# A four-layer block on one core: when x is normalised, in what order the search steps run, and which engine splits the small weights

## The chip, the cores and the metric

The kernel runs on one core of a Trainium2 chip. The metric is the device time of one execution in microseconds (us). The engines are TensorE (PE: matmuls and transposes; PEld is its weight load), VectorE (DVE), ScalarE (ACT), GpSimd (POOL) and SyncE (SP), which here only issues DMAs. Each engine runs its own list of instructions in order; engines wait for one another on semaphores.

## The reference

`x` is 8 batches x 256 channels x 1024, `ctx` has the same shape. Four layers are added to x one after the other, each on a layer-normed x:

```python
x = x + xattn0(layernorm(x), ctx, conv_w, gamma, beta)
x = x + ffn0(layernorm(x), A, B, Wr, br)              # 8 experts of rank 16, soft router
x = x + xattn1(layernorm(x), ctx)                     # softmax attention over ctx
x = x + ffn1(layernorm(x), W_base, b_base, W_router, A_stack, B_stack)   # 1024x1024 plus top-2 of 8 experts
```

The change lies in the first layer:

```python
_, topk_idx = top_k(moveaxis(ctx, 1, 2), 154)   # per column: the 154 largest of 256 channels of ctx
crucial = mask * x;  sub = (1 - mask) * x
c_max, c_avg = max(crucial), mean(crucial);  s_max, s_avg = max(sub), mean(sub)   # over channels
A1 = sigmoid(relu(batchnorm(conv7(c_max, c_avg))));  A2 = the same of (s_max, s_avg)
return crucial * A1 + sub * A2
```

The batch norm takes its mean and variance over all batches, so nothing of x can be gated until all 8 batches have been through.

## The kernel before

The program has two stages. `phase_channels` computes the mask and the two gates for all batches; it also turns and splits the small weights. `phase_stream` then streams x in 16 tiles of 128 rows through the four layers. A barrier stands between them.

In the first stage a batch of `ctx` is turned by TensorE (`turn_keys`, L411), copied by ScalarE to `keys` (L276), and the 154th largest key of every column is found by search: four passes of ScalarE count the keys above a level (`count_pass`, L266), and after each VectorE corrects the level (`steer_by`, L550 to L575, some ten instructions on 128x8). A fifth pass is VectorE's own (`last_pass`). `put_away` (L589) then pushes the keys above the level out of the way into `shut`; `nearest` (L594, MAX8) takes the eight largest of the rest, and `end_key` picks the exact key. TensorE sums a flag over the partitions (`prove`, L446), and `settle` (L609) reads it back and writes the mask, with a slow path behind a branch for the case that the search went wrong.

Meanwhile x of the batch is loaded, its statistics are taken on ScalarE, GpSimd normalises it (`normalise`, L364, writes `xn`), TensorE turns it into `x_ps` (`turn_x`, L432) and sums its rows (`sum_x`, L440). `features` on VectorE takes the maxima of mask * x (L644, which also writes `cruc`) and of the rest (L652). GpSimd's `gather` (L369 to L375) folds `cruc` to sums.

The batches overlap by hand: VectorE's step b does nearest, end_key and settle of batch b-2, the first and second steer of b, the third and fourth of b-1, the features of b-2, last_pass and put_away of b-1. TensorE's step b is prove(b-2), the sums and turns of keys b+1, turn_x(b-1), sum_x(b-1); so prove(b) stands behind turn_x(b) and sum_x(b) in its list. Each order is fixed by the code; nothing plans it.

Six weight matrices (A, the router and B of each of the two expert layers) go through the same engines in batches 0 and 1: SyncE loads them one by one into two halves of `cruc`, TensorE turns them (L400), ScalarE writes the high half in f16 (L257), VectorE the remainder (L536).

Of the kernel before, what the change touches and what calls it, by code (L numbers as in the profile page):

```python
# [13 lines left out]
P = 128  # L14
# [9 lines left out]
H = 8  # L24
# [58 lines left out]
def phase_channels(nc, sb, ps, sem, sems, env):  # L83
# [10 lines left out]
    with scope:  # L94
# [7 lines left out]
        w_in = [cruc[:, 4 * s:4 * s + 4, :].rearrange("p u c -> p (u c)") for s in range(2)]  # L102
# [12 lines left out]
        count = sb("count", [P, DC], F32, scope)  # L115
        level = sb("level", [P, DC], F32, scope)
# [43 lines left out]
        w_loaded, w_turned = sems("w_loaded"), sems("w_turned")  # L160
# [11 lines left out]
        crucial_done, split, folding, folded = (  # L172
            sem(n) for n in ("crucial_done", "split", "folding", "folded"))
        maps_clear, taps_in, last_summed = sem("maps_clear"), sem("taps_in"), sem("last_summed")
# [13 lines left out]
        items = []  # L188
        for i, (a, w, bm) in enumerate(((env["A0"], env["Wr0"], env["B0"]), (env["A1"], env["Wr1"], env["B1"]))):
            items.append((a.rearrange("h r d -> (h r) d"), HR, P, into_down(i, 0, HR), None))  # L190
            items.append((w, H, H, into_down(i, HR, WA), None))
            items.append((bm.rearrange("h (c p) r -> p c h r", p=P), P, P, into_up(i), "up"))
        arrived, per_slot = [], [0, 0]
        for n, item in enumerate(items):
            per_slot[n % 2] += 16 * (DC if item[4] == "up" else 1)
            arrived.append(per_slot[n % 2])
        N_ITEMS = len(items)
        AFTER_PASS = {(0, 0): (0,), (0, 1): (1,), (0, 2): (2,), (0, 3): (3,), (1, 0): (4,), (1, 1): (5,)}
# [7 lines left out]
        def _(sp):  # L206
            def load_weights(n):
                src, rows, _, _, kind = items[n]
                s = n % 2
                if n >= 2:  # L210
                    sp.wait_ge(w_turned[s], n // 2)
                if kind == "up":
                    for c in range(DC):
                        sp.dma_start(w_in[s][:, c * P:(c + 1) * P].rearrange("p (h r) -> p h r", h=H),
                                     src[:, c]).then_inc(w_loaded[s], 16)
                else:
                    sp.dma_start(w_in[s][0:rows, :], src).then_inc(w_loaded[s], 16)
# [14 lines left out]
            load_weights(0)  # L232
            sp.dma_start(taps[:, :], env["conv_w"].rearrange("a c t -> (a c t)").partition_broadcast(P)).then_inc(taps_in, 16)
            load_weights(1)
            load_keys(1)
# [5 lines left out]
            for n in range(2, N_ITEMS):  # L241
                load_weights(n)
# [6 lines left out]
        def _(act):  # L249
            act.dma_start(c_in[0][0][:, :], ctx_in[0, 0:P, :]).then_inc(c_loaded[0][0], 16)  # L250

            def hi_parts(n):
                _, _, cols, dest, _ = items[n]
                act.wait_ge(w_turned[n % 2], n // 2 + 1)
                for half in range(2):
                    src = w_ps[n % 2][:, half * HALF:(half + 1) * HALF].rearrange("p (c n) -> p c n", c=4)[:, :, 0:cols]
                    last = act.activation(dest("hi", half), src, ACT.Copy, scale=WS)  # L257
                last.then_inc(w_hi, 1)
# [41 lines left out]
            def step(b):  # L300
                passes = ((b, 0), (b - 1, 2), (b, 1), (b - 1, 3))
                for place, (c, i) in enumerate(passes):
# [3 lines left out]
                    for n in AFTER_PASS.get((b, place), ()):  # L306
                        hi_parts(n)
# [9 lines left out]
            copy_keys(0, range(4))  # L317
            for b in range(B + 1):
                step(b)
# [11 lines left out]
        def _(pool):  # L331
# [58 lines left out]
        def _(pe):  # L390
            pe.wait_ge(const_ready, 14)

            def turn_weights(n):
                _, rows, cols, _, _ = items[n]
                s = n % 2
                pe.wait_ge(w_loaded[s], arrived[n])
                if n >= 2:
                    pe.wait_ge(w_split, n - 1)
                for c in range(DC):
                    last = pe.transpose(w_ps[s][:, c * P:c * P + cols], w_in[s][0:rows, c * P:(c + 1) * P],  # L400
                                        ident[0:rows, 0:rows])
                last.then_inc(w_turned[s], 1)
# [45 lines left out]
            def step(b):  # L448
# [5 lines left out]
                if b == 0:  # L454
                    for n in range(0, 4):
                        turn_weights(n)
                if b == 1:
                    for n in range(4, N_ITEMS):
                        turn_weights(n)
                    pe.wait_ge(w_split, N_ITEMS)  # L460
# [8 lines left out]
            sum_keys(0)  # L469
# [7 lines left out]
            pe.wait_ge(chain, 2 * TAPS)  # L477
# [13 lines left out]
        def _(dve):  # L491
# [22 lines left out]
            dve.wait_ge(taps_in, 16)  # L514
            dve.wait_ge(const_ready, 14)
            for ch in range(2):
                for t in range(TAPS):
# [3 lines left out]
                    else:  # L521
                        link(dve.scalar_tensor_tensor(band[ch][:, :], wide[:, t:t + 384], w, band[ch][:, :],
                                                      ALU.mult, ALU.add))
            dve.memset(maps[:, :, :, :, :].rearrange("p a b c d -> p (a b c d)"), 0.0).then_inc(maps_clear, 1)

# [5 lines left out]
            def lo_parts(n):  # L531
                _, _, cols, dest, _ = items[n]
                dve.wait_ge(w_hi, n + 1)
                for half in range(2):
                    src = w_ps[n % 2][:, half * HALF:(half + 1) * HALF].rearrange("p (c n) -> p c n", c=4)[:, :, 0:cols]
# [848 lines left out]
```

## Time and profile before

| | |
|---|---|
| time, median of 3 runs | 783.65 us (783.48 to 786.47) |
| the profiled execution | 784.37 us, its span 782.6 us |
| busy in the span | PE 609.3 us, DVE 584.0, ACT 359.5, POOL 183.1 |
| granted TensorE clock, mean | 0.801 of full speed |
| first stage | 0 to 296 us |

The page cuts the span into 40 slices of 19.6 us; each digit is a tenth of the slice. In the first 15 slices DVE is the busiest engine and the granted clock is at half; from slice 21 on PE is at nine tenths at full clock.

```profile
PE   6543777566725523666599999999999999999997
DVE  5213898999889974776878888888888878867542
ACT  2558976977974225633423532533335323223100
POOL 1010314303413300031231242142412421424110
PEclk9555555555555555778799999999999999999999
```

Where a reader wants to know what an engine waited for, the bracket at a row's end names it: [12.13 <-PE x_ps L400] is 12.13 us idle, ended by what PE wrote to x_ps at line 400.

### The profile page before, as it was taken

The page shows a single profiled execution, that of the slowest core. Times are in us where ns is not written, and L with a number is a line of the kernel's source. Part 1 is how long each engine was busy: PE and PEld are TensorE (multiplying, and loading weights), DVE is VectorE, ACT ScalarE, POOL GpSimd, SP SyncE. Part 2 cuts the span into 40 slices and gives each one's busy share as a digit, 9 for nine tenths or more (in the row PEclk, how much of TensorE's full clock was granted, in tenths as well). Part 3 has the DMA queues.
Part 4 walks back from the last instruction along what each step waited for, and adds up shares of the span by engine and source line. Part 5 has one row for each costly group of instructions (what it writes and reads, how often), then busy time and mean ns, then how long its engine had stood idle before and what let it go on. Part 6 is the DMA issues. An engine that isn't in the chain of part 4 may idle for free.

```text
span 782.6 us, 12343 instructions
## 1 busy us (share of the span) xinstructions
PE 609.3 (78%) x3922; PEld 452.2 (58%) x3922; DVE 584.0 (75%) x1624; ACT 359.5 (46%) x1001; POOL 183.1 (23%) x216
## 2 busy tenths in 40 slices
PE   6543777566725523666599999999999999999997
PEld 5543777565625523554466666666666666666643
DVE  5213898999889974776878888888888878867542
ACT  2558976977974225633423532533335323223100
POOL 1010314303413300031231242142412421424110
PEclk9555555555555555778799999999999999999999
DMA  5380022202100007313002021120220200200001
GB/s 217 57 241 1 28 81 108 85 26 108 54 2 0 1 1 268 108 53 110 0 30 80 28 81 54 54 93 15 81 80 28 79 28 29 82 0 29 28 28 54
DMA packets 30409, 49.49 MB, mean 63 GB/s; under 512 B 18688, under 2 KB 18688, under 8 KB 30352
## 3 DMA queue, kind: packets, MB, share of 16 engines
q1 hardware_dynamic: 30208, 48.32, 18.3%
q10 hardware_dynamic: 144, 0.52, 0.2%
q8 instruction: 22, 0.36, 0.2%
q14 instruction: 35, 0.29, 0.1%
HBM read 40.45 MB, written 8.39 MB: 62 GB/s over the span
## 4 chain that ended last, share of the span: by engine, by line
PE 48%; DVE 8%; issue 3%; ACT 2%; POOL 1%; DVEq 0%; POOLq 0%
PE bank L758 28%; PE q_small L758 5%; PE turned_ps L810 5%; PE f_small L758 2%; PE turned_ps L1016 2%; PE turned_ps L1010 2%; PE l_small L758 2%; DVE resid L1191 1%; DVE nq_st L788 1%; DVE resid L1277 1%; DVE nl_st L788 1%; ACT gate L1120 1%; DVE nq_lo L820 1%; DVE nf_lo L820 1%; ACT base_hi L1127 1%
## 5 line engine op out<-in xcount | busy, mean ns | idle before, releaser
L266 ACT ACTIVATE compared<-keys,lower 128x256 bf16<-128x256 f32 x256 | 126.0, 495 | 40.2 <-DVE lower L542 25.6
L758 PE MATMUL bank<-base_hi,nf_hi 128*128 128x512 f16 x256 | 97.1, 379 | 0.9 <-DVE resid L1191 0.9
L758 PE MATMUL bank<-base_lo,nf_hi 128*128 128x512 f16 x256 | 97.0, 379 | 0.0
L758 PE MATMUL bank<-base_hi,nf_lo 128*128 128x512 f16 x256 | 97.0, 379 | 0.0
L421 PE MATMUL aim_ps<-ones,c_in 128*128 128x1 f32 x256 | 53.0, 341 | 10.9 <-issue 10.3
L421 PEld LDWEIGHTS aim_ps<-ones,c_in 128*128 128x128 f32 x256 | 52.8, 318 | 11.6 <-issue 11.6
L1191 DVE SCALAR_TENSOR_TENSOR resid<-bank,resid 128x512 f32<-128x512 f32 (+1 forms) x64 | 42.4, 688 | 17.5 <-PE bank L758 17.5
L432 PE MATMUL x_ps<-ident,xn 128*128 128x128 f32 x128 | 28.3, 413 | 33.0 <-DVE maps L652 33.0
L1120 ACT ACTIVATE gate<-mask,coef,dcoef 128x128 f32<-128x128 uint8 (+1 forms) x128 | 50.8, 483 | 3.7 <-PE turned_ps L1016 2.9
L411 PE MATMUL c_ps<-ident,c_in 128*128 128x128 f32 x128 | 31.1, 426 | 23.5 <-ACT keys L276 23.5
L266 ACT ACTIVATION_READ_ACCUMULATOR compared<-keys,lower 128x1 f32 x256 | 48.1, 188 | 0.0
L816 ACT ACTIVATE nq_hi<-turned_ps 128x1024 f16<-128x1024 f32 x16 | 16.4, 1023 | 69.1 <-PE turned_ps L810 69.1
L432 PEld LDWEIGHTS x_ps<-ident,xn 128*128 128x128 f32 x128 | 25.8, 223 | 35.0 <-issue 27.3
L796 POOL TENSOR_SCALAR nf_ve<-nf_mv 128x1 f32<-128x1 f32 x16 | 3.5, 219 | 181.1 <-issue 118.1
L758 PE MATMUL bank<-ctx_parts,e_hi 128*128 128x512 f16 x128 | 41.0, 404 | 5.3 <-DVE e_lo L1262 5.3
L364 POOL TENSOR_SCALAR xn<-x_in,rstd_x,shift 128x1024 f32<-128x1024 f32 x16 | 19.0, 1195 | 106.1 <-DVE maps L644 106.0
L758 PE MATMUL q_small<-ctx_parts,nq_hi 128*128 128x256 f16 x256 | 42.8, 273 | 0.0
L758 PEld LDWEIGHTS bank<-base_hi,nf_lo 128*128 128x128 f16 x256 | 25.0, 98 | 30.2
L981 POOL TENSOR_TENSOR resid<-resid,bias_bc 128x1024 f32<-128x1024 f32 (+1 forms) x16 | 37.8, 2359 | 20.2 <-DVE nf_xn L803 20.2
L411 PEld LDWEIGHTS c_ps<-ident,c_in 128*128 128x128 f32 x128 | 26.5, 234 | 26.7 <-ACT keys L276 14.4
L440 PEld LDWEIGHTS sums_ps<-ones,xn 128*128 128x128 f32 x256 | 41.2, 255 | 0.0
L440 PE MATMUL sums_ps<-ones,xn 128*128 128x1 f32 x256 | 40.4, 292 | 0.0
(216 smaller groups left out, 1641.0 us busy)
## 6 DMA issues: line engine op xcount, KB each, us to landing
x_in<-in_x_dram SPq DMA_DIRECT2D x16, 512.0 KB, 4.2
resid<-in_x_dram SPq DMA_DIRECT2D x16, 512.0 KB, 4.1
q_c_in<-in_ctx_dram SPq DMA_DIRECT2D x16, 512.0 KB, 3.3
out_dram<-resid SPq DMA_DIRECT2D x16, 512.0 KB, 2.9
c_in<-in_ctx_dram SPq DMA_DIRECT2D x15, 512.0 KB, 6.5
b_in<-in_L_ffn_W_base_dram SPq DMA_DIRECT2D x8, 512.0 KB, 4.6
c_in<-in_ctx_dram ACTq DMA_DIRECT2D x1, 512.0 KB, 4.8
cruc<-in_L_ffn_A_dram SPq DMA_DIRECT2D x1, 512.0 KB
```

Source lines behind the costliest of these rows:

```text
L266: last = act.activation(compared[b % 2][:, u, :], keys[b % 3][:, u, :], ACT.Sign, bias=lower[b % 3][:, u:u + 1], accum_out=signs[b % 3][:, ...
L364: pool.tensor_scalar(xn[h][:, :], x_in[b % 2][h][:, :], rstd_x[:, n:n + 1], shift[:, h:h + 1], ALU.mult, ALU.add).then_inc(x_normed, 1)
L411: last = pe.transpose(c_ps[:, at:at + P], c_in[b % 2][h][:, c * P:(c + 1) * P], ident[:, :])
L421: last = pe.matmul(mom_ps[b % 2][:, c:c + 1], c_in[b % 2][h][:, c * P:(c + 1) * P], ones[:, 0:1], start=(h == 0), stop=(h == CH - 1))
L432: last = pe.transpose(x_ps[:, u, h * P:(h + 1) * P], xn[h][:, u * P:(u + 1) * P], ident[:, :])
L440: last = pe.matmul(sum_ps[:, DC * b + c:DC * b + c + 1], xn[h][:, c * P:(c + 1) * P], ones[:, 0:1], start=(h == 0), stop=(h == CH - 1))
L758: last = pe.matmul(acc, w, m, start=(first and n == 0), stop=(final and n == len(pairs) - 1))
L810: last = pe.transpose(self.turned_ps[:, c * P:(c + 1) * P], self.xn[:, c * P:(c + 1) * P], self.ident[:, :])
L816: act.activation(self.hi[s][:, :], self.turned_ps[:, :], ACT.Copy).then_inc(self.hi_ready, 1)
L981: pool.tensor_tensor(r, r, bias_bc[:, :], ALU.add).then_inc(f_biased, 1)
L1120: last = act.activation(gate[:, c, :], mask[:, batch, c, half * P:(half + 1) * P], ACT.Identity, bias=coef[:, 1, bass.ds(n, 1)], scale=dco ...
L1191: dve.scalar_tensor_tensor(r, acc[:, :], scale, r, ALU.mult, ALU.add).then_inc(added, 1)
```

## The change

Six things change, all in the first stage.

- **x is normalised later.** `normalise(b)` waited until the first maximum of batch b-1 was written (`crucial_done`); it now waits until `put_away(b)` has written `shut` (`shut_ready`), that is one step later, at the start of the step that takes the features of b.
- **The maxima are no longer cut in two.** VectorE did the eight crucial maxima, then the second steer, then the eight others. Now all sixteen come before the second steer.
- **Weights**: all six have a buffer of their own in `cruc`, `xn` and `shut`, which are idle at first; SyncE issues four early, ScalarE issues the two B matrices (16 DMAs) right after its first copies of keys. VectorE now makes both halves (`split_weights`); ScalarE's part is gone. Their order is A0, Wr0, A1, Wr1, B0, B1.
- **Row means of batch 0** are taken by VectorE from the copied keys; TensorE's sums for it are gone, so its first turns come at once.
- **The bands** of the convolution (two times seven instructions) move from the very start into step 0, around the second steer.
- SyncE loads batch 1's keys ahead of the weights.

```diff
-        w_in = [cruc[:, 4 * s:4 * s + 4, :].rearrange("p u c -> p (u c)") for s in range(2)]
+        w_in = [cruc_half[0], xn[0], cruc_half[1], xn[1], shut_half[0], shut_half[1]]
...
+            def load_ups():
+                for n in (4, 5):
+                    src = items[n][0]
+                    for c in range(DC):
+                        act.dma_start(w_in[n][:, c * P:(c + 1) * P].rearrange("p (h r) -> p h r", h=H),
+                                      src[:, c]).then_inc(w_loaded[n], 16)
...
             copy_keys(0, range(4))
+            load_ups()
             for b in range(B + 1):
                 step(b)
...
                 if b >= 1:
                     pool.wait_ge(x_turned, 4 * b)
                     pool.wait_ge(x_summed, b)
-                    pool.wait_ge(crucial_done, DC * (b - 1) + 1)
+                else:
+                    pool.wait_ge(w_turned, 4)
+                pool.wait_ge(shut_ready, b + 1)
...
-            sum_keys(0)
+            for h in range(CH):
+                pe.wait_ge(c_loaded[0][h], 16)
             turn_keys(0, range(4))
...
+            for n in range(4):
+                dve.wait_ge(keys_copied, n + 1)
+                last = dve.tensor_reduce(row_sum[:, 2 * n:2 * n + 2], keys[0][:, 2 * n:2 * n + 2, :], AX_X, ALU.add)
+            link(last)
...
                 for half in range(2):
-                    src = w_ps[n % 2][:, half * HALF:(half + 1) * HALF].rearrange("p (c n) -> p c n", c=4)[:, :, 0:cols]
-                    last = dve.scalar_tensor_tensor(dest("lo", half), src, WS, dest("hi", half), ALU.mult, ALU.subtract)
+                    last = dve.tensor_scalar(dest("hi", half), src[half], WS, None, ALU.mult)
+                link(last)
+                for half in range(2):
+                    last = dve.scalar_tensor_tensor(dest("lo", half), src[half], WS, dest("hi", half), ALU.mult, ALU.subtract)
                 last.then_inc(w_split, 1)
...
-                link(dve.scalar_tensor_tensor(shut[:, :, :], above[:, :, :], -FAR_BELOW, keys[b % 3][:, :, :], ALU.mult,
-                                              ALU.add))
+                dve.scalar_tensor_tensor(shut[:, :, :], above[:, :, :], -FAR_BELOW, keys[b % 3][:, :, :], ALU.mult,
+                                         ALU.add).then_inc(shut_ready, 1)
+                dve.wait_ge(shut_ready, b + 1)
...
-                    work_left = features(q)
-                    for _ in range(8):
-                        next(work_left)
+                    features(q)
+                if b == 0:
+                    make_band(0)
                 if real(b):
                     steer_by(b, 1)
-                for n in AFTER_PASS.get((b, 2), ()) + AFTER_PASS.get((b, 3), ()):
-                    lo_parts(n)
-                for _ in work_left or ():
-                    pass
+                weights(2)
+                if b == 0:
+                    make_band(1)
```

GpSimd's list for batch 1's x and batch 0's sums, before:

```order
L364 TENSOR_SCALAR xn<-x_in,rstd_x,shift 128x1024 [waits x_summed,crucial_done,x_turned,x_shift]
L364 TENSOR_SCALAR xn<-x_in,rstd_x,shift 128x1024
L369 TENSOR_TENSOR fold<-cruc 128x1024 [waits crucial_done]
L371 TENSOR_TENSOR fold<-fold 128x8x64 [waits folding]
L373 TENSOR_TENSOR fold<-fold 128x8x32 [waits folding]
L375 TENSOR_TENSOR part_sums<-fold 128x128 [waits folding]
```

And in the changed kernel:

```order
L353 TENSOR_SCALAR xn<-x_in,rstd_x,shift 128x1024 [waits x_summed,shut_ready,x_turned,x_shift]
L353 TENSOR_SCALAR xn<-x_in,rstd_x,shift 128x1024
L358 TENSOR_TENSOR fold<-cruc 128x1024 [waits crucial_done]
L360 TENSOR_TENSOR fold<-fold 128x8x64 [waits folding]
L362 TENSOR_TENSOR fold<-fold 128x8x32 [waits folding]
L364 TENSOR_TENSOR part_sums<-fold 128x128 [waits folding]
```

The list is the same; the wait of the first instruction is on VectorE's put_away, no longer on a maximum.

TensorE's list around batch 0's x, which reads what GpSimd wrote, in the changed kernel (`n_good` is the flag that `settle` waits for):

```order
L420 MATMUL x_ps<-ident,xn 128x128 [waits x_normed]
L420 MATMUL x_ps<-ident,xn 128x128 x15
L428 MATMUL sums_ps<-ones,xn 128x1 x16
L434 MATMUL sums_ps<-n_good,ones 128x1 [waits proof]
L409 MATMUL aim_ps<-ones,c_in 128x1 [waits aimed0,c_loaded11,c_loaded10]
```

Apart from the line numbers these rows stand so in the kernel before too; nothing moved here.

ScalarE's list at the start of the changed kernel (`shut` is the buffer the B matrices land in):

```order
L264 ACTIVATE keys<-c_ps 128x512 [waits c_turned] x4
L245 DMA shut<-in_L_ffn_B_dram 128x8x16 x8
L245 DMA shut<-in_L_ffn_B_stack_dram 128x8x16 x8
L254 ACTIVATE compared,signs<-keys,lower 128x256 [waits aimed0,keys_copied]
L254 ACTIVATE compared,signs<-keys,lower 128x256 x7
```

Before, the copies and the first count stood next to each other; sixteen DMA issues now stand between them.

## Rows read from the trace of the kernel before

**Rows 1.** Busy time by stage: stretch, its length, each engine busy (instructions), clock, DMA.
```profile
82.20:284.90 202.70, 119.76 (x605) 115.01 (x604) 189.18 (x753) 144.13 (x506) 57.44 (x63) 0.53 0.13 48
296.00:782.60 486.60, 441.42 (x3072) 292.60 (x3072) 361.36 (x752) 169.31 (x353) 118.22 (x128) 0.95 0.17 61
```

**Rows 2.** Timeline of VectorE, batch 1: start us, length us, line, operation.
```profile
108.42 2.28 DVE L589 SCALAR_TENSOR_TENSOR shut<-above,keys 128x2048 f32<-128x2048 bf16 x1
110.74 2.71 DVE L594 MAX8 near<-shut 128x8 f32<-128x256 f32 x8
115.36 0.14 DVE L609 TENSOR_SCALAR failed<-sums_ps 1x1 int32<-1x1 f32 x1
```

**Rows 3.** Timeline of GpSimd, batch 2's x and batch 1's sums.
```profile
121.48 2.37 POOL L364 TENSOR_SCALAR xn<-x_in,rstd_x,shift 128x1024 f32<-128x1024 f32 x2 [16.49 <-DVE maps L644]
123.82 2.35 POOL L369 TENSOR_TENSOR fold<-cruc 128x1024 f32<-128x1024 f32 x1
```

**Rows 4.** Timeline of TensorE around the turning of x, two batches.
```profile
133.54 3.78 PE L440 MATMUL sums_ps<-ones,xn 128*128 128x1 f32 x32
...
241.12 3.65 PE L432 MATMUL x_ps<-ident,xn 128*128 128x128 f32 x16 [15.24 <-DVE maps L652]
244.56 6.83 PE L440 MATMUL sums_ps<-ones,xn 128*128 128x1 f32 x32
253.67 0.59 PE L446 MATMUL sums_ps<-n_good,ones 128*128 128x1 f32 x2 [2.29 <-DVE steps_down L602]
```

**Rows 5.** Timeline of VectorE: batch 6, the flag read back.
```profile
247.95 2.29 DVE L589 SCALAR_TENSOR_TENSOR shut<-above,keys 128x2048 f32<-128x2048 bf16 x1
254.37 0.14 DVE L609 TENSOR_SCALAR failed<-sums_ps 1x1 int32<-1x1 f32 x1 [0.38 <-PE sums_ps L446]
```

**Rows 6.** The same columns as rows 1, over the short sums.
```profile
133.60:137.30 3.70, 3.70 (x33) 3.63 (x32) 3.55 (x19) 0.00 (x0) 0.00 (x0) 0.96 0.00 0
```

**Rows 7.** Groups by line, first 350 us: busy, mean ns, then idle before.
```profile
L440 PE MATMUL sums_ps<-ones,xn 128*128 128x1 f32 x256 | 40.4, 292 | 0.0
L522 DVE SCALAR_TENSOR_TENSOR band<-wide,taps,band 128x384 f32<-128x384 f32 x12 | 7.4, 619 | 0.4
L536 DVE SCALAR_TENSOR_TENSOR up_lo<-x_ps,up_hi 128x512 f16<-128x512 f32 x4 | 2.6, 686 | 8.3 <-ACT up_hi L257 8.3
```

**Rows 8.** Timeline of VectorE beside that: one steer, its first and last rows.
```profile
123.59 0.29 DVE L550 TENSOR_SCALAR off<-signs 128x8 f32<-128x8 f32 x1
123.91 2.28 DVE L551 TENSOR_TENSOR far<-off 128x8 f32<-128x8 f32 x1
129.09 0.18 DVE L571 TENSOR_SCALAR gain<-bend,first_gain 128x8 f32<-128x8 f32 x1
```

**Rows 9.** Timeline of VectorE late in the stage: a steer behind both maxima.
```profile
263.74 1.21 DVE L550 TENSOR_SCALAR off<-signs 128x8 f32<-128x8 f32 x1
266.86 0.17 DVE L575 SCALAR_TENSOR_TENSOR level<-lower,go 128x8 f32<-128x8 f32 x1
```

**Rows 10.** Timeline of the first 82 us: ScalarE, then TensorE, then VectorE.
```profile
18.32 0.51 ACT L266 ACTIVATE compared<-keys,lower 128x256 bf16<-128x256 f32 x1
45.63 0.49 ACT L266 ACTIVATE compared<-keys,lower 128x256 bf16<-128x256 f32 x1
61.78 0.28 ACT L257 ACTIVATE down_hi<-x_ps 128x32 f16<-128x32 f32 x2 [12.13 <-PE x_ps L400]
...
7.08 6.97 PE L421 MATMUL aim_ps<-ones,c_in 128*128 128x1 f32 x32
...
22.40 0.17 DVE L550 TENSOR_SCALAR off<-signs 128x8 f32<-128x8 f32 x1 [4.30 <-ACT compared L266]
74.83 0.17 DVE L550 TENSOR_SCALAR off<-signs 128x8 f32<-128x8 f32 x1 [2.22 <-ACT compared L266]
79.95 2.28 DVE L589 SCALAR_TENSOR_TENSOR shut<-above,keys 128x2048 f32<-128x2048 bf16 x1
```

**Rows 11.** DMA issues into the maxima's buffer: ns min/median/max, first and last start.
```profile
L214 SPq DMA_DIRECT2D cruc<-in_L_ffn_B_stack_dram x8: 372/613/996, 38.1 to 42.5; - x8
```

More of the change, by code:

```diff
@@ L101, in phase_channels @@
         fold = sb("fold", [P, DC, C // 2], F32, scope)
-        w_in = [cruc[:, 4 * s:4 * s + 4, :].rearrange("p u c -> p (u c)") for s in range(2)]
+        cruc_half, shut_half = ([t[:, 4 * s:4 * s + 4, :].rearrange("p u c -> p (u c)") for s in range(2)]
+                                for t in (cruc, shut))
+        w_in = [cruc_half[0], xn[0], cruc_half[1], xn[1], shut_half[0], shut_half[1]]
         above = sb("above", [P, DC, C], BF16, scope)
@@ L207, in load_weights @@
             def load_weights(n):
[L208 to L217, printed above, removed]
+                src, rows, _, _, _ = items[n]
+                sp.dma_start(w_in[n][0:rows, :], src).then_inc(w_loaded[n], 16)
             def load_keys(b):
@@ L301, in step @@
                 passes = ((b, 0), (b - 1, 2), (b, 1), (b - 1, 3))
-                for place, (c, i) in enumerate(passes):
+                for c, i in passes:
                     if real(c):
@@ L399, in turn_weights @@
                 for c in range(DC):
-                    last = pe.transpose(w_ps[s][:, c * P:c * P + cols], w_in[s][0:rows, c * P:(c + 1) * P],
+                    last = pe.transpose(w_ps[n % 2][:, c * P:c * P + cols], w_in[n][0:rows, c * P:(c + 1) * P],
                                         ident[0:rows, 0:rows])
-                last.then_inc(w_turned[s], 1)
+                last.then_inc(w_turned, 1)
             def turn_keys(b, groups):
@@ L513, in _, with make_band @@
             dve.tensor_scalar(ms[:, :], scale_ps[:, :], KS * KS / P, None, ALU.mult).then_inc(scale_ms, 1)
-            dve.wait_ge(taps_in, 16)
-            dve.wait_ge(const_ready, 14)
-            for ch in range(2):
+            def make_band(ch):
+                dve.wait_ge(taps_in, 16)
+                dve.wait_ge(const_ready, 14)
                 for t in range(TAPS):
@@ L521, in _ @@
                     else:
-                        link(dve.scalar_tensor_tensor(band[ch][:, :], wide[:, t:t + 384], w, band[ch][:, :],
-                                                      ALU.mult, ALU.add))
+                        ins = dve.scalar_tensor_tensor(band[ch][:, :], wide[:, t:t + 384], w, band[ch][:, :],
+                                                       ALU.mult, ALU.add)
+                        if t < TAPS - 1:
+                            link(ins)
+                        else:
+                            ins.then_inc(banded, 1)
             dve.memset(maps[:, :, :, :, :].rearrange("p a b c d -> p (a b c d)"), 0.0).then_inc(maps_clear, 1)
+            for n in range(4):
+                dve.wait_ge(keys_copied, n + 1)
+                last = dve.tensor_reduce(row_sum[:, 2 * n:2 * n + 2], keys[0][:, 2 * n:2 * n + 2, :], AX_X, ALU.add)
+            link(last)
             dve.wait_ge(scale_root, 1)
@@ L662, in step, with weights @@
                 q, p = b - 2, b - 1
+                def weights(place):
+                    for n in SPLIT_IN.get((b, place), ()):
+                        split_weights(n)
                 if real(q):
```

75 lines of the change are left out of this document (30 added, 45 removed).

## The prediction

> **What bounds the kernel now.** I read the busy times by stage first. From 82 to 285 us VectorE is busy 189.2 of 202.7 us while TensorE has 119.8 and GpSimd 57.4 [rows 1]: there the batches go at VectorE's pace, and the change reorders just that. From 296 us on TensorE is busy 441 of 487 us at 0.95 of its clock, on code that the change leaves alone; I carry those 487 us over as they are. So the question is only when the first stage ends. Next I read VectorE's timeline step by step, with one eye on the engines that it waits for. I count a batch from the end of put_away, here 108.42 + 2.28 = 110.70 [rows 2]. MAX8 follows (2.71 us), then end_key and the first steer, and at 115.36 settle reads back the flag: 4.66 us after put_away's end. It waits for nothing there, since TensorE has been idle: the turns and sums of x were long done, and only the one flag matmul was to come.
>
> **Normalising x later.** This is the largest term. The new wait puts x of batch b behind put_away(b). In TensorE's list, turn_x(b) and sum_x(b) stand ahead of prove(b), and settle(b) waits for prove(b). So the whole path of x now lies between put_away and settle: GpSimd normalises in 2.37 us [rows 3]; TensorE turns, 3.45 us from its first transpose to its first sum (241.12 to 244.56) [rows 4]; the row sums; then the flag matmul, from whose start to VectorE's reading 0.70 us pass (253.67 [rows 4] to 254.37 [rows 5]). The two handovers in front I take at 0.1 us each, as between the flag's end at 254.26 and 254.37. What is unsure is the row sums: 3.78 us in one batch, 6.83 in another [rows 4]. Over the short ones the granted clock was 0.96 [rows 6], that is its upper level of 2.4 GHz, while its mean over the stage is 0.53 [rows 1], near the lower. Over the stage the eight batches took 40.4 us [rows 7], 5.05 each, and I take that mean; the ends are 3.8 and 6.8. I do not take the long one for all, although TensorE will have sat idle ahead of each turn_x, as it had for 15.24 us in the long case.
>
> Sum: 0.1 + 2.4 + 0.1 + 3.45 + 5.05 + 0.7 = 11.8 us from put_away to settle instead of 4.66: 7.1 us more in each of the six batches with a first steer in between. In the last two there is no such steer and settle came after 4.14 us (247.95 + 2.29 to 254.37 [rows 5]); there 7.7 us. In all 6 x 7.1 + 2 x 7.7 = 58 us. With the short sums it is 48, with the long 72. Nothing covers it: behind settle's wait stand in VectorE's list the mask, the third steer, the maxima and all else, and ScalarE's fourth count waits for the third steer. ScalarE itself has slack for that (it is busy 144 of 202.7 us [rows 1]), so it adds no wait of its own.
>
> Does the normalising collide with MAX8 beside it? 2.4 us fit under 2.71. GpSimd's big operations do hold up VectorE elsewhere: a steer's 128x8 multiply took 2.28 us beside the fold of 2.35 us [rows 3, 8]. I take no cost here; the bounds are 0 and 2.4 us a batch, and nothing below zero, since MAX8 and the normalising did not meet before. The Trainium skill (SBUF — State Buffer, Who interferes with whom) says that a VectorE instruction with two inputs in SBUF competes with GpSimd's reads and one with a single such input does not. By that rule the multiply must stall, as it did, and MAX8 must not.
>
> **The maxima in one piece.** Before, the second steer ran beside GpSimd's normalising and folds: it took from 123.59 to 129.27, and the next maxima began there, 5.6 us in all [rows 8]. A batch late in the stage already has the new arrangement, both maxima and then a steer, with only the tail of the folds left beside it: from 263.74 to 267.05 it took 3.3 us [rows 9], and the second steer has one or two short instructions more, so 3.4. Saved: 2.2 us in each of six batches, 13.2 us. The bounds are 1.5 and 4.0 (no stall at all), since the normalising also leaves this place. In the last two steps nothing changes here.
>
> **The start, up to put_away(0).** Before, it ended at 79.95 + 2.28 = 82.2 [rows 10]. Now:
> - TensorE's sums of batch 0 (6.97 us [rows 10]) go. The keys' copies end at 18.3 now, just ahead of the first count, and would end near 11.3. VectorE's means need about 1 us more, which ScalarE's issues cover.
> - But ScalarE issues 16 DMAs before its first count. SyncE's issues of the same kind took 0.61 us in the median and grew from 0.37 to 1.0 [rows 11], 5.4 us for eight. At that pace ScalarE is free at 22.2 instead of 18.3. At 11 us the DMA engines still carry all the large loads that were moved up, which would stretch the issues; were they to drain only behind those, ScalarE would be free near 31. I take 27. The Trainium skill (DMA: Bandwidth & Descriptors, Issuing engines are not separate DMA queues) has the issue as usually small beside the transfer. If it were nil, the count would begin near 13 and the total come out 14 us lower; the rows of the same DMAs on SyncE speak against that.
> - From the first count VectorE's list decides: count 4.1 (18.32 to 22.40 [rows 10]), steer 0.95 (its plain length in the trace), split of A0 (four instructions of 0.69 [rows 7]) 2.7, of the small one 0.6, TensorE's turn of the third and its split 4.3, bands 2 x 4.35 (0.619 each and 0.42 [rows 7]), steer 1.7, aim 0.3: 23.3 us. Batch 1's first count begins at 27 + 23.3 = 50.3 (before 45.63 [rows 10]).
> - From there to put_away(0) took 36.6 us, with 12.13 in which ScalarE waited for a turned weight [rows 10]. That wait leaves ScalarE, but VectorE now waits for the fourth weight behind TensorE's 7 us of key sums, turn of keys and turn: about 10.5 us. Then steers 3.3, two splits 5.4, and from the fourth steer to the end 7.4 (74.83 to 82.23 [rows 10]): 26.6 us.
> So put_away(0) ends at 76.9: 5 us won, between 10 and 1 by ScalarE's issues.
>
> **The sum.** 784.4 (the profiled execution) + 58 - 13.2 - 5.3 = 824; the median shown is 0.7 us below that execution, so about 823.5 us.
>
> **The rivals.**
> 1. *The sums always run at half clock.* The long sums shown came 3.65 us of turns after an idle time of 15.24 us [rows 4]; the changed kernel makes an idle time of some ten us ahead of every turn_x. Against it: the turns ahead of the sums are themselves work, and 40.4 us over eight batches means that more than half were short. Price 8 x 1.8 = 14 us: 838 us.
> 2. *Short sums and quick issues.* Sums of 3.8 us (-10) and ScalarE free at 22 (-5): 808 us.
> 3. *The normalising stalls MAX8* or is stalled by it, by 2.4 us a batch: 843 us.
> 4. *Not slower: the flag comes back in time.* If prove did not stand behind x in TensorE's list, or the path of x took no longer than what VectorE does meanwhile, the two gains would be left: 784.4 - 13.2 - 5.3 = 766 us. The point from which it decides: the gains are 18.5 us over 8 batches, so the flag would have to be back within about 7 us of put_away's end. Normalising and turning alone take 5.9, and the shortest sums seen add 3.8. For it speaks only that each wait before was hidden.
>
> **How the numbers follow.** Forecast 0.56, rival 1 0.18, rival 2 0.16, rival 3 0.05, rival 4 0.05. The range takes in rivals 1 and 2 with a little for the start: 804 to 841. What a measurement of this kernel can tell from no change is about 0.5%, 4 us. Faster by more 0.04, within 0.01, slower by more 0.95.
>
> **What would show it.** In the changed profile: GpSimd's xn beginning 0.1 to 0.2 us after shut's end, beside MAX8; `failed` 10.5 to 13.6 us after shut's end, with a wait of 6 to 9 us put down to the flag's matmul, eight times; the second steer at 3.4 us; a batch about 5 us longer than before; the first count on ScalarE between 22 and 31 us; put_away(0) ending between 72 and 81. I am wrong if `failed` stands within 7 us of shut's end, or if the stage behind 296 us changes its length.

## The result, and the profile after

The changed kernel takes 811.84 us (median of 4 runs, 807.35 to 813.74) against 784.32 us for the kernel before in the same comparison: ratio 1.034, 95% interval 1.029 to 1.039. It is slower by about 27 us. Forecast were 823.5 us with a range of 804 to 841. The profiled execution took 810.1 us, its span 808.2 us.

The busy time by stage, in the columns of [rows 1]: the first line is the batches from the end of put_away(0), the second the code behind the barrier.

```profile
80.30:308.00 227.70, 120.64 (x640) 116.22 (x640) 183.26 (x739) 142.26 (x495) 60.14 (x65) 0.54 0.14 52
322.00:808.20 486.20, 442.08 (x3072) 291.42 (x3072) 364.26 (x752) 169.16 (x353) 116.55 (x128) 0.95 0.17 61
```

The second stage is what it was (442.1 us of TensorE at 0.95; before 441.4 at 0.95). The first stage's last gate operation ends at 321.14 instead of 295.62: that is 25.5 of the 25.7 us that lie between the two profiled executions (784.4 and 810.1). VectorE is no longer busy 93% of the batches' time but 80%. The waits of 80 to 296 us say what it waits for (columns: who waits, for whom, us in all, times, longest):

```profile
POOL xn L353 <- DVE shut L595: 187.1, 8, 31.4
PE x_ps L420 <- POOL xn L353: 101.9, 8, 22.1
DVE failed L616 <- PE sums_ps L434: 27.5, 7, 5.5
```

Read downwards it is the chain that the prediction drew: GpSimd waits for put_away, TensorE for GpSimd, VectorE for TensorE's flag. But 27.5 us, or 31.2 with the eighth wait (3.66 us, behind 296), is much less than the 58 forecast, and the timeline shows why. Batch 2 on VectorE (start us, length us, line, operation, bracket = idle time before it and what ended it), to be held beside [rows 2, 8]:

```profile
139.22 2.28 DVE L595 SCALAR_TENSOR_TENSOR shut<-above,keys 128x2048 f32<-128x2048 bf16 x1
141.54 2.71 DVE L601 MAX8 near<-shut 128x8 f32<-128x256 f32 x8
144.28 2.19 DVE L606 TENSOR_TENSOR steps_down<-near 128x56 f32<-128x56 f32 x1
146.40 0.20 DVE L607 TENSOR_TENSOR pick<-order,rank 128x56 f32<-128x56 f32 x1
146.64 1.19 DVE L609 SCALAR_TENSOR_TENSOR steps_down<-steps_down,pick 128x56 f32<-128x56 f32 x1
148.24 0.34 DVE L556 TENSOR_SCALAR off<-signs 128x8 f32<-128x8 f32 x1
151.79 0.14 DVE L616 TENSOR_SCALAR failed<-sums_ps 1x1 int32<-1x1 f32 x1 [2.39 <-PE sums_ps L434]
161.17 0.17 DVE L556 TENSOR_SCALAR off<-signs 128x8 f32<-128x8 f32 x1
162.79 0.17 DVE L556 TENSOR_SCALAR off<-signs 128x8 f32<-128x8 f32 x1
```

GpSimd and TensorE in the same stretch, beside [rows 3, 4]:

```profile
141.71 2.38 POOL L353 TENSOR_SCALAR xn<-x_in,rstd_x,shift 128x1024 f32<-128x1024 f32 x2 [21.72 <-DVE shut L595]
144.05 2.36 POOL L358 TENSOR_TENSOR fold<-cruc 128x1024 f32<-128x1024 f32 x1
146.48 1.27 POOL L360 TENSOR_TENSOR fold<-fold 128x512 f32<-128x512 f32 x1
...
144.14 3.67 PE L420 MATMUL x_ps<-ident,xn 128*128 128x128 f32 x16 [10.94 <-POOL xn L353]
147.61 3.72 PE L428 MATMUL sums_ps<-ones,xn 128*128 128x1 f32 x32
151.19 0.57 PE L434 MATMUL sums_ps<-n_good,ones 128*128 128x1 f32 x2
```

From put_away's end (141.50) to the flag (151.79) pass 10.29 us instead of 4.66. The eight batches have 10.3 to 10.5 six times and 13.4 twice, 88.8 us in all against 36.2 before: 52.6 us more. Yet VectorE idles only 2.39 us here, since on the way it was already held up. The folds follow the normalising in GpSimd's list, so they moved with it: they now begin at 144.05, beside end_key, whose first subtraction takes 2.19 us instead of 0.22 and whose third instruction 1.19. The wait for the flag covers that. Batch 0, for which no folds of an earlier batch exist, shows the other case: its flag comes after 10.31 us too, and VectorE waits 5.55 of them. And the second steer, which the folds had stretched to 5.6 us [rows 8], now takes 1.6 us (161.17 to 162.79, where the next steer begins), with GpSimd idle beside it. Six times 4.0 and once 1.8 (the last batch's fourth steer) are 26 us given back. 52.6 - 26 - 1.9 (put_away(0) ends at 80.3, before at 82.2) = 25, and 25.5 are seen.

The start, on ScalarE, beside [rows 10, 11] (ACTq are its DMA issues):

```profile
10.96 14.92 ACTq L245 DMA_DIRECT2D shut<-in_L_ffn_B_dram  x8
25.91 5.75 ACTq L245 DMA_DIRECT2D shut<-in_L_ffn_B_stack_dram  x8
31.77 0.51 ACT L254 ACTIVATE compared<-keys,lower 128x256 bf16<-128x256 f32 x1 [20.22 <-issue]
54.41 0.51 ACT L254 ACTIVATE compared<-keys,lower 128x256 bf16<-128x256 f32 x1 [6.96 <-DVE lower L548]
```

The first eight issues took 14.92 us, 1.9 each, the next eight 0.72 each. The first count begins at 31.8, 13.5 us later than before.

### The profile page after: what moved, and what is told of

Read it like the earlier page. It is cut to its first block, busy times and chain, and to the rows that moved or that the text cites. A ratio compares the mean times of both kernels' runs of the same rounds, so it can differ in the third digit from the quotient of the medians.

```text
span 808.2 us, 12285 instructions
## 1 busy us (share of the span) xinstructions
PE 599.5 (74%) x3890; PEld 441.1 (55%) x3890; DVE 591.3 (73%) x1640; ACT 357.2 (44%) x989; POOL 181.4 (22%) x216
## 4 chain that ended last, share of the span: by engine, by line
PE 46%; DVE 8%; issue 3%; ACT 2%; POOL 1%; DVEq 0%; POOLq 0%
PE bank L764 27%; PE q_small L764 5%; PE turned_ps L816 5%; PE f_small L764 2%; DVE resid L1197 2%; PE turned_ps L1016 2%; PE turned_ps L1022 2%; PE l_small L764 2%; DVE nq_st L794 1%; DVE nl_st L794 1%; ACT gate L1126 1%; DVE nq_lo L826 1%; DVE nf_lo L826 1%; ACT base_hi L1133 1%; DVE nl_lo L826 0%
## 5 line engine op out<-in xcount | busy, mean ns | idle before, releaser
L420 PEld LDWEIGHTS x_ps<-ident,xn 128*128 128x128 f32 x128 | 25.9, 224 | 104.5 <-POOL xn L353 104.5
L409 PE MATMUL aim_ps<-ones,c_in 128*128 128x1 f32 x224 | 47.2, 345 | 15.4 <-DVE lower L548 11.0
L409 PEld LDWEIGHTS aim_ps<-ones,c_in 128*128 128x128 f32 x224 | 46.9, 323 | 16.3 <-issue 16.2
L987 POOL TENSOR_TENSOR resid<-resid,bias_bc 128x1024 f32<-128x1024 f32 (+1 forms) x16 | 37.8, 2363 | 23.1 <-DVE nf_xn L809 23.1
L764 PEld LDWEIGHTS bank<-base_hi,nf_hi 128*128 128x128 f16 x256 | 25.0, 98 | 26.8 <-DVE resid L1197 1.6
L1158 ACT ACTIVATE f_low_hi<-f_small 128x128 f16<-128x128 f32 x16 | 4.4, 278 | 78.0 <-PE f_small L1054 78.0
L764 PEld LDWEIGHTS bank<-base_lo,nf_hi 128*128 128x128 f16 x256 | 25.1, 98 | 25.2
L428 PEld LDWEIGHTS sums_ps<-ones,xn 128*128 128x128 f32 x256 | 37.6, 236 | 0.0
```

Source lines behind the costliest of these rows:

```text
L409: last = pe.matmul(mom_ps[b % 2][:, c:c + 1], c_in[b % 2][h][:, c * P:(c + 1) * P], ones[:, 0:1], start=(h == 0), stop=(h == CH - 1))
L420: last = pe.transpose(x_ps[:, u, h * P:(h + 1) * P], xn[h][:, u * P:(u + 1) * P], ident[:, :])
L428: last = pe.matmul(sum_ps[:, DC * b + c:DC * b + c + 1], xn[h][:, c * P:(c + 1) * P], ones[:, 0:1], start=(h == 0), stop=(h == CH - 1))
L764: last = pe.matmul(acc, w, m, start=(first and n == 0), stop=(final and n == len(pairs) - 1))
L987: pool.tensor_tensor(r, r, bias_bc[:, :], ALU.add).then_inc(f_biased, 1)
```

## The experiments

Each was timed against the kernel before in three rounds; its executions lie between 780.8 and 786.8 us, the medians 784.0 to 785.6.

**Late x alone.** The kernel before, with `normalise` moved behind put_away (which now raises a semaphore for it) and nothing else.

```diff
-                    pool.wait_ge(crucial_done, DC * (b - 1) + 1)
+                pool.wait_ge(shut_ready, b + 1)
...
-                link(dve.scalar_tensor_tensor(shut[:, :, :], above[:, :, :], -FAR_BELOW, keys[b % 3][:, :, :], ALU.mult,
-                                              ALU.add))
+                dve.scalar_tensor_tensor(shut[:, :, :], above[:, :, :], -FAR_BELOW, keys[b % 3][:, :, :], ALU.mult,
+                                         ALU.add).then_inc(shut_ready, 1)
+                dve.wait_ge(shut_ready, b + 1)
```

> The kernel before with one part of the change alone: x is normalised after put_away. Theory A (the flag comes back behind the path of x, and GpSimd's folds, which stand behind the normalising in its list, ride along into the wait): settle moves from 4.66 to about 10.3 or 13.4 us behind put_away, mean 11.1, which costs 6 x 6.4 + 2 x 6.9 = 52 us; the second steer goes from 5.6 us to its plain 1.6, the fourth steer of the last batches from 3.3 to 1.5, which gives back 26. In all 784.3 + 26 = 810 us, between 805 and 825. Rival B (the folds stay beside the second steer, and the changed kernel's smaller loss has another cause): 784.3 + 52 - 8 = 828 us and more. Rival C (late x costs little and the slowdown lies in the start): within 5 us of 784.

Measured: 811.0 us, ratio 1.035 (1.031 to 1.040). One edit of the six is enough for the whole loss. The flag comes back 10.3 us behind put_away in six batches, 13.4 in two. The second steer is again plain, although the maxima are still cut in two around it: 1.6 us from 131.50.

**All but late x.** The changed kernel with the old wait.

```diff
+                    pool.wait_ge(crucial_done, DC * (b - 1) + 1)
-                pool.wait_ge(shut_ready, b + 1)
```

> The changed kernel with x normalised again at the first maximum of the batch before; all else as changed. Theory A: the flag is back 4.66 us behind put_away in all eight steps, 6.4 us sooner in the mean (51 us), while the second steer pays 1.8 us for the folds again in seven steps (13 us): 811.8 - 51 + 13 = 774 us, faster than the kernel before. Rival D (half of the slowdown is the start, where ScalarE's first count waits for its DMA issues): the start is 2 us better than before by the trace, so by it too no more than 10 us can remain; above 790 us would speak for another cause in the steady batches.

Measured: 772.78 us, ratio 0.986 (0.982 to 0.990). The flag is back after 4.7 us in six batches and 4.1 in two. The rest of the change makes the kernel 11.5 us faster; with it in place, late x costs 39 us.

**The maxima in one piece alone.**

```diff
-                    for _ in range(8):
-                        next(work_left)
+                    for _ in work_left:
+                        pass
```

> The kernel before with only the sixteen maxima in one piece, x normalised when it was before. Theory A: GpSimd then folds from the end of the eight crucial maxima on, 2.6 us before the second steer, so that steer takes 3.4 us instead of 5.6; six batches, 13 us: 771 us. Rival: the stalls only move into the maxima (two of their inputs, x_ps and cruc, are read beside GpSimd's folds) and nothing is won: 784 us.

Measured: 773.21 us, ratio 0.987 (0.984 to 0.990). Here the second steer stands beside the folds' tail, as in [rows 9]; its first row and that of the steer behind it:

```profile
125.89 1.21 DVE L550 TENSOR_SCALAR off<-signs 128x8 f32<-128x8 f32 x1
129.36 0.17 DVE L550 TENSOR_SCALAR off<-signs 128x8 f32<-128x8 f32 x1
```

3.5 us, close to the 3.4 forecast. The six steers give back 12.8 us in the trace, put_away(0) ends 2.1 us later, and the medians fall by 11.4 us, which is all that "all but late x" gained. So the other edits together (weights, row means, bands, order of the loads) gained nothing that these two runs (772.78 and 773.21) can tell apart.

The three runs and the changed kernel make a square: with x at its old place the rest of the change is worth 11.5 us (784.3 to 772.8), with x late it is worth nothing (811.0 to 811.8). The prediction counted the gain of the maxima and the cost of late x as two terms; both take the same stall from the second steer, and it can go only once.

**The folds back beside the second steer.** The changed kernel, with GpSimd's folds ahead of the normalising.

```diff
                 if real(b - 1):
                     scale_and_shift(b - 1)
-                    normalise(b - 1)
                 if real(b - 2) and b - 2 < B - 1:
                     gather(b - 2)
+                if real(b - 1):
+                    normalise(b - 1)
```

> The changed kernel with one difference: in GpSimd's list the folds of a batch stand ahead of the normalising of the next, so they no longer wait for put_away and begin as soon as the crucial maxima are written. Theory (the folds' ride behind the late normalising is what the prediction overlooked, and it is worth 1.8 us a batch): the folds lie beside the second steer again, which then takes 3.4 us instead of 1.6 in seven batches; end_key loses its 2.19 and 1.19 us stalls, but the wait for the flag takes that up, and the flag still comes 10.3 to 13.4 us after put_away. 811.8 + 7 x 1.8 = 824.4 us (821 to 828), which is the place where the prediction put the whole kernel. Rival (where the folds lie does not matter, the second steer is plain for another reason, such as the maxima in one piece): 812. Second rival (the folds' stall in end_key also delays the flag): the flag comes about 3 us sooner and the time is near 800.

Measured: 827.91 us (826.27 to 835.37), ratio 1.053 (1.051 to 1.055): the theory's, just below its upper bound of 828. VectorE in batch 2, then the fold beside the steer:

```profile
151.46 0.22 DVE L607 TENSOR_TENSOR steps_down<-near 128x56 f32<-128x56 f32 x1
162.07 0.14 DVE L617 TENSOR_SCALAR failed<-sums_ps 1x1 int32<-1x1 f32 x1 [8.64 <-PE sums_ps L435]
171.44 1.14 DVE L557 TENSOR_SCALAR off<-signs 128x8 f32<-128x8 f32 x1
171.29 1.27 POOL L360 TENSOR_TENSOR fold<-fold 128x512 f32<-128x512 f32 x1
```

end_key's subtraction is back at 0.22 us, and the steer from 171.44 takes 3.4. The wait for the flag is 8.6 us, in a batch with long row sums; where the sums were long in the changed kernel it was 5.5. The flag itself comes 10.3 to 13.5 us behind put_away, as there. So the folds' old stall in end_key was covered by the wait, and this is the kernel that the prediction worked out. The profiled execution was the slowest of the six, 835.4 us: six of its batches had row sums of 6.8 us, where the changed kernel's had two. Four times 3.1 us more is half of its distance; the steers are the other half (810.1 + 12.4 + 12.6 = 835.1).

**The flag ahead of x.** TensorE's `prove` moves ahead of turn_x; the row sums must then wait until VectorE has read the flag, since both write one buffer.

```diff
-                if real(b - 2):
-                    prove(b - 2)
...
                 if real(b - 1):
+                    prove(b - 1)
                     turn_x(b - 1)
                     sum_x(b - 1)
...
-                if b >= 1:
-                    pe.wait_ge(proven, b)
+                pe.wait_ge(proven, b + 1)
```

> The changed kernel with TensorE's flag matmul ahead of the turns and sums of the same batch's x (and the sums waiting for settle, since they write the flag's bank). Theory A: settle no longer waits for x, but the folds, which still ride behind the normalising, now stall end_key and the first steer in the open: settle at about 7.9 us behind put_away (in the changed kernel VectorE was ready there, 2.4 us before the flag came), against a mean of 11.1 now: 8 x 3.2 = 26 us less, 786 us. Rival B (the folds cost nothing there): settle at 4.66, 52 us less, 760 us.

Measured: 794.43 us, ratio 1.012 (1.009 to 1.015), 17 us better than the changed kernel and 8 worse than expected. VectorE doesn't wait for the flag any more but for a count; TensorE in batch 2:

```profile
145.07 0.59 PE L433 MATMUL sums_ps<-n_good,ones 128*128 128x1 f32 x2 [5.36 <-DVE steps_down L607]
145.52 3.65 PE L420 MATMUL x_ps<-ident,xn 128*128 128x128 f32 x16
150.40 6.99 PE L427 MATMUL sums_ps<-ones,xn 128*128 128x1 f32 x32 [1.23 <-DVEq L642]
157.25 6.97 PE L409 MATMUL aim_ps<-ones,c_in 128*128 128x1 f32 x32
```

And its waits from 80 to 290 us:

```profile
ACT keys L264 <- PE c_ps L399: 35.1, 10, 9.2
DVE off L554 <- ACT compared L254: 14.1, 8, 2.9
```

The sums of x now run behind the flag and push the next batch's key sums and turns back; ScalarE gets its keys late, its counts end late, and VectorE's steer waits for them. The sums also ran long, about 7 us, in seven of the eight batches; how much of the delay is their length and how much their place was not separated. The folds still stall end_key (2.17 us), and no wait covers that now.

**The same with the folds ahead of the normalising.** The edits of the last two together.

> The run with the flag first, and in GpSimd's list the folds of the batch before ahead of the normalising instead of behind it. Theory A: the folds leave end_key and the first steer and go back beside the second steer. Settle at 4.7 us behind put_away instead of 8.3 in the mean (29 us less over eight), the second steer or the last fourth steer 1.8 us longer in seven steps (13 us more): 794.4 - 29 + 13 = 778 us. Rival B (the folds cost nothing in the wait and the flag-first run was held up by ScalarE's late counts alone, because TensorE's sums moved behind settle): settle stays near 8 and the time near 794 us or above.

Measured: 791.11 us, ratio 1.009 (1.006 to 1.012): 13 us above the forecast of 778. The flag is read 4.1 to 5.0 us behind put_away in four batches only, as forecast, and after 7.3 to 8.9 us in the other four, where the first steer ahead of it waits for its count; the steers' wait for counts has grown from 14.1 to 19.5 us. So half of the gain at the flag came (15.3 us of 29), and the second steers took 12.4 of it.

**Row sums behind the key sums,** to shorten that path. Its base is the last run with B loaded by SyncE as well; that base took 778.7 us and is reported below, behind "B by SyncE". Against it one thing moves:

```diff
+                if real(b - 2):
+                    sum_x(b - 2)
                 if real(b + 1):
                     turn_keys(b + 1, (2, 3))
                 if real(b - 1):
                     prove(b - 1)
                     turn_x(b - 1)
-                    sum_x(b - 1)
```

> The run with late x, flag first, folds first and B by SyncE (778.7 us), and now TensorE's sums of x moved once more, behind the key sums and half of the key turns of the next step. Theory E: what that run still lost was ScalarE's key copies, 19 us in which VectorE's first steer waited for counts, since TensorE took its key sums only behind the sums of x, which wait for settle. Then the steer waits are gone, settle is at 4.7 us in every batch, and the time is that of the early x with B by SyncE, 759 us: late x costs nothing once no list has it ahead of what is waited for. Rival F (x normalised after put_away is late for the maxima in any case): VectorE waits at the maxima for x_turned, and the time stays above 770 us.

Measured: 776.0 us, ratio 0.991 (0.988 to 0.994): a miss. Expected were 759 us. TensorE in the batch that took 30.15 us, then GpSimd and SyncE:

```profile
163.71 6.95 PE L406 MATMUL aim_ps<-ones,c_in 128*128 128x1 f32 x32 [3.46 <-issue]
170.53 1.95 PE L396 MATMUL c_ps<-ident,c_in 128*128 128x128 f32 x8
172.27 6.83 PE L424 MATMUL sums_ps<-ones,xn 128*128 128x1 f32 x32
178.96 1.95 PE L396 MATMUL c_ps<-ident,c_in 128*128 128x128 f32 x8
...
153.00 2.38 POOL L349 TENSOR_SCALAR xn<-x_in,rstd_x,shift 128x1024 f32<-128x1024 f32 x2 [8.53 <-DVE shut L591]
155.40 0.80 SPq L220 DMA_DIRECT2D x_in<-in_x_dram  x2
156.25 0.91 SPq L214 DMA_DIRECT2D c_in<-in_ctx_dram  x2
```

The sums now stand between the two halves of the keys' turns, so the second half is late by 6.8 us and ScalarE waits 4.9 us for it in four of six batches; its count ends up to 4.6 us behind the steer that needs it. The key sums begin late too (163.71), and here another list is behind it. The normalising frees the buffer of x at 155.38; SyncE, which waits for that, issues the next x at 155.40 and the keys only behind it, at 156.25, and these loads took 6.1 to 6.9 us to land, to about 163.6. The aim that the key sums also need was written at 150.5. So late x makes the next keys late as well. That is read from one trace; no run had SyncE's loads in another order. The wait that rival F names isn't there, though the time is above its 770: x is turned by 160.25, and the maxima begin at 166.58.

Of the three orders of TensorE's list tried with x late and B on SyncE, the best took 776.0 us; with x early it is 759.35, below.

**B loaded by SyncE.** The changed kernel with the sixteen issues on SyncE, behind the load of x of batch 0.

```diff
             copy_keys(0, range(4))
-            load_ups()
...
             load_x(0)
+            for n in (4, 5):
+                for c in range(DC):
+                    sp.dma_start(w_in[n][:, c * P:(c + 1) * P].rearrange("p (h r) -> p h r", h=H),
+                                 items[n][0][:, c]).then_inc(w_loaded[n], 16)
```

> The changed kernel with the 16 loads of the B matrices issued by SyncE behind batch 0's x instead of by ScalarE. Theory A (ScalarE's first count stood behind its own issues, 10.96 to 31.7 us): the first count begins near 12.9, and then the third weight's turn and the bands decide; batch 1's first count near 40 us instead of 54.3, put_away(0) near 66 instead of 80.3: 811.8 - 14 = 798 us. Rival: the loads themselves are late (batch 2's keys stand behind them on SyncE, or the DMA engines are full until 30 us either way) and no more than 5 us is won: 807 us or more.

Measured: 801.52 us, ratio 1.025 (1.019 to 1.032). The first count begins at 13.11 (changed kernel 31.77), put_away(0) ends at 66.8 instead of 80.3. Of these 13.5 us the medians show 10.3; the profiled execution had three long row sums where the changed kernel's had two, which takes 3.1 us back in it. The expectation was 798, the rival's 807 or more. SyncE's issues:

```profile
5.57 13.45 SPq L230 DMA_DIRECT2D shut<-in_L_ffn_B_dram  x8
19.06 6.11 SPq L230 DMA_DIRECT2D shut<-in_L_ffn_B_stack_dram  x8
```

They cost the same there, 19.6 us; nobody waits behind them.

**B by SyncE and all but late x,** then **B by SyncE with the flag and the folds first.**

> The changed kernel with both: x normalised at the first maximum of the batch before, and the B matrices loaded by SyncE. If the two terms are independent, 772.8 - 14 = 759 us. If the start's gain is given back later (VectorE waits for keys that SyncE loads behind the B matrices), 770 us.

> The changed kernel with x still normalised behind put_away, but the flag ahead of x on TensorE, the folds ahead of the normalising on GpSimd, and the B matrices loaded by SyncE. By theory A 778 - 14 = 764 us: the late normalising itself is harmless once nothing waits behind it. If TensorE's sums behind settle hold up the keys of the next batch but one, 5 to 10 us more.

Measured: 759.35 us, ratio 0.968 (0.964 to 0.972), as expected; and 778.7 us, ratio 0.993 (0.990 to 0.996), against 764 expected: the steers wait 18.6 us for their counts, as they did without SyncE's loads. Compared with "all but late x" SyncE's loads give 13.4 us.

**The folds where nothing minds them.** On top of the 759 us kernel: the large fold waits until last_pass has begun, the small ones until MAX8 begins. Both VectorE operations have one tensor input.

```diff
                 pool.wait_ge(crucial_done, DC * b + DC)
+                pool.wait_ge(leveled, b + 2)
...
                 pool.wait_ge(folding, 3 * b + 1)
+                pool.wait_ge(shut_ready, b + 2)
...
+                    if u == 0:
+                        last.then_inc(leveled, 1)
```

> The early x with B by SyncE (759.3 us), and GpSimd's folds moved away from the second steer: the large one starts with VectorE's last pass, the three smaller ones with MAX8. Both have one input in SBUF, and neither was seen to be slowed or to slow GpSimd. If so, the second steer (last batches: the fourth) goes from 3.4 to 1.6 us, 1.8 us in seven steps: 759.3 - 12.6 = 747 us. If the last pass or MAX8 stalls behind the folds, 2.4 us a batch come back and nothing is won or it is slower: 759 to 765 us.

Measured: 745.2 us, ratio 0.951 (0.948 to 0.954). GpSimd's folds, then VectorE beside them:

```profile
135.20 2.37 POOL L356 TENSOR_TENSOR fold<-cruc 128x1024 f32<-128x1024 f32 x1 [6.22 <-DVE above L587]
140.64 1.27 POOL L359 TENSOR_TENSOR fold<-fold 128x512 f32<-128x512 f32 x1 [3.07 <-DVE shut L596]
...
135.37 0.47 DVE L587 TENSOR_SCALAR_CACHE_REDUCE above<-keys,level 128x256 bf16<-128x256 f32 x1
140.53 2.71 DVE L602 MAX8 near<-shut 128x8 f32<-128x256 f32 x8
143.28 0.22 DVE L607 TENSOR_TENSOR steps_down<-near 128x56 f32<-128x56 f32 x1
```

Neither side is slowed: the folds take 2.37 and 1.27 us as ever, the pass 0.47 a piece, MAX8 2.71, end_key 0.22. Every batch is 1.8 us shorter (24.9 for 26.7, 23.1 for 24.9).

**The bands in step 1.** On top of the last run: `make_band` twice behind batch 1's first steer instead of in step 0, and B loaded behind batch 2's keys.

> As the run with the folds covered, and the two bands moved from step 0 into step 1, behind batch 1's first steer, where VectorE waits about 5 us for the fourth weight's turn; SyncE loads batch 2's keys ahead of the B matrices, so that TensorE's key sums can start earlier. Batch 1's first count comes 8.7 us sooner (32 us instead of 40.8); of that the bands take back what their 8.7 us exceed the wait: 5 us won, 742 us. If the B matrices are now too late for their turn, 747 us or more.

Measured: 741.68 us, ratio 0.946 (0.944 to 0.948), 42 us faster than the kernel before and 70 faster than the changed one. put_away(0) ends at 63.9, in the last run at 67.6.

## Why the prediction was right, and where it was not

*The path of x between put_away and settle* held in its place and nearly in its size. xn begins 0.2 us after shut's end in all eight batches; the path measured 10.29 us where the sums are short (0.21 + 2.38 + 0.05 + 3.47 + 3.58 + 0.60) and 13.4 where they are long. The term that was mis-sized are the row sums: 5.05 us were taken from the mean of [rows 7], while they ran short six times and long twice. In all 52.6 us, forecast 58.

*VectorE's wait of 6 to 9 us, eight times,* was wrong: it is 2.4 to 5.5 us. The step took all that VectorE does before settle as unchanged, 4.66 us. It was 7.9 in five batches and 6.7 in the last two, stretched by the folds, and 4.8 only in batch 0. So the cost to the batch was the same while the wait was less.

*The second steer at 3.4 us, 13.2 saved,* is the step that failed. It said that "only the tail of the folds" would be left beside it. The order of GpSimd's list was shown ahead of the prediction: the folds stand behind xn. If xn moves, they move. The steer took 1.6 us, 26 us were saved, and the bound of 4.0 a batch that the prediction gave ("no stall at all") was the value. The last batch's fourth steer, where "nothing changes", lost its stall of 1.8 us too. With the folds put back the steer took 3.4 us and the kernel 827.9.

*MAX8 beside the normalising* held at no cost: 2.71 us beside 2.38. The Trainium skill (SBUF — State Buffer, Who interferes with whom) has it so, and says also that a VectorE instruction with two inputs in SBUF contends with a GpSimd instruction that reads SBUF; the trace agrees with 2.19 us for end_key's subtraction beside the fold of 2.36. The rule was applied to MAX8 and the steer, but not to end_key, the other two-input work nearby.

*The start.* ScalarE's issues were taken to end at 27; they ended at 31.7, just past the 31 that was given for DMAs that drain only behind the large loads. put_away(0) ended at 80.3, forecast 76.9: 1.9 us won, not 5.3. From the first count on the working held: batch 1's first count 22.6 us later (23.3), put_away(0) 25.9 us after that (26.6).

So three terms missed, two of them to the same side: 824 - 5.4 for the path - 12.8 for the steers + 3.4 for the start = 809, and the profiled execution took 810.1. A batch came out 3.0 us longer in the mean (seven batches took 190.6 us before and 211.9 after), not about 5. The sign rested on the first term, and there the mechanism was right. That 811.8 us lies in the range is in part luck: the lower bound of 804 was set for short sums and quick issues, not for a steer without a stall. *Of the rivals,* "not slower" stands refuted by its own condition: the flag came 10.3 us after put_away, not within 7. "Short sums and quick issues" names 808 us, near the measured time, but by another way: its sums came true in six batches, its quick issues did not. "The sums always at half clock" didn't come in the changed kernel, but nearly so in the profiled execution with the folds first (six of eight).

## What to carry to other kernels

When a wait is moved, move with it everything that stands behind the waiting instruction in its engine's list, and whatever waits for it in other lists, SyncE's loads among them, and ask of each such operation which stall it takes away at the old place and which it makes at the new one. Two edits that relieve the same stall are not added; the pair needs a run or a working of its own. Where GpSimd's work stalls VectorE's, put it beside an operation that isn't slowed: here two waits did that for the folds and brought 14 us.

## What the runs showed of the hardware

**Slow issues at the start.** Eight issues took 14.92 us on ScalarE and 13.45 on SyncE, the next eight 5.75 and 6.11, while before, later in the kernel, eight took 5.4 [rows 11]. In the changed kernel the DMA engines moved 294 GB/s from 11 to 26 us, beside the first eight, and 89 from 26 to 32, beside the next. Whether ScalarE or SyncE issued made little difference. Slow issues and large loads came together; that the loads were the cause was not tested. The Trainium skill (DMA: Bandwidth & Descriptors, Issuing engines are not separate DMA queues) says that the time to initiate a DMA is usually small relative to the DMA itself; here each of the first eight took 1.9 us to issue against a median of 4.1 from issue to landing. The sixteen held ScalarE for 20.7 us, and taking them off it was worth 10 to 13 us.

**The same 32 matmuls in 3.7 or 6.8 us.** Two windows of the changed kernel over row sums, a short and a long, both right behind the turns of x and an idle time of about ten us (columns of [rows 1]):

```profile
147.70:151.10 3.40, 3.40 (x33) 3.40 (x32) 1.53 (x9) 1.61 (x7) 2.33 (x6) 1.00 0.83 317
176.40:179.40 3.00, 3.00 (x17) 3.00 (x16) 1.52 (x9) 1.21 (x5) 2.34 (x6) 0.50 0.97 389
...
172.84 3.68 PE L420 MATMUL x_ps<-ident,xn 128*128 128x128 f32 x16 [9.74 <-POOL xn L353]
```

The last row is the turns ahead of the long sums; those ahead of the short ones are shown above (144.14). The granted clock was 1.00 in one and 0.50 in the other, that is 2.4 and 1.2 GHz. What TensorE did just before was alike in both: idle for 10.94 and 9.74 us, then turns of 3.67 and 3.68. Which batch gets which was not settled. It matters only where a wait stands behind the sums, as with x late. The six executions of the kernel with the folds first spread over 9 us; this may be why, but only one of them was profiled.
